# Four stacked graph layers on one core: the order of the heads' small work, the form of one small scaling, and which operand is the weight in the last layer

### What is the reference?

```python
def gat_layer(x, graph, W, b):                     # layer 1, for each of 8 heads
    h = x @ W
    s = jnp.einsum('bnd,bmd->bnm', h, h) * graph
    s = jnp.where(s == 0.0, NEG_INF, s)
    a = jax.nn.softmax(s, axis=2)
    return jnp.einsum('bnm,bmd->bnd', a, h) + b
...
Wh = jnp.einsum('bnf,of->bno', h, W)               # layer 3
e1 = Wh @ a[:F_OUT]
e2 = Wh @ a[F_OUT:]
e = jax.nn.leaky_relu(e1[:, :, None] + e2[:, None, :], negative_slope=ALPHA)
att = jnp.where(adj[None, :, :] > 0, e, NEG)
att = jax.nn.softmax(att, axis=-1)
h_prime = jnp.einsum('bij,bjo->bio', att, Wh)
return jax.nn.elu(h_prime)
```

### What does the change do?

In layer 1 the small work moves to other slots `t`: on TensorE the second part of each half's attention, the spread of the inverse sums and the products for the next unit come a slot earlier; on VectorE the scaling and the adding of the output come a slot earlier, and the inversion of the second half's sums moves from slot 0 of the next unit to slot 7. The high part of the inverse sums is made by a two-tensor instruction in place of a one-tensor one (the second operation, a maximum with the unscaled value, changes nothing as the scale is over 1).

In layer 3 the product has the features (and a column of ones, for the row sums) as the weight and 512 transposed columns as the moving operand; the result, 65 x 512, is copied out and turned back by four transposes for each half. The leaky rectifier is made before the exponent as a sum of a scaled part and a rectified part: one rectifier on ScalarE, one addition on GpSimd, one exponent on ScalarE. The input is staged by DMA, two batches ahead, and the copies of the turned input move from ScalarE to VectorE.

```diff
@@ -1287,18 +1287,17 @@
 
                     if first:
                         return
-                    if t == 0:
-                        attend(u - 1, 0, 4)
-                        if not second:
-                            times_wout(2 * u - 3, q)
+                    if t == 0 and not second:
+                        times_wout(2 * u - 3, q)
+                    if t == 1:
+                        spread_sums(2 * u - 1)
                     if t == 2:
-                        spread_sums(2 * u - 1)
                         times_w(u - 1, 1 - q, 0, second)
-                    if t == 3:
                         turned(u - 1, 1)
                         attend(u - 1, 1, 0)
+                    if t == 3:
+                        attend(u - 1, 1, 4)
                     if t == 4:
-                        attend(u - 1, 1, 4)
                         times_wout(2 * u - 2, 1 - q)
                     if t == 6:
                         times_w(u - 1, 1 - q, 1)
@@ -1311,17 +1310,19 @@
                                 pe.wait_ge(S["gt"], u + 2)
                             pe.wait_ge(S["masked"], NT * u + t + 1)
                             scores(*new)
-                        if t == 6:
-                            spread_sums(2 * u, first)
                         behind(u, q, t, first, second)
                         if not last:
-                            if t == 1:
+                            if t == 0:
                                 g_product(u + 1)
                             if t == 3:
                                 g_transpose(u + 1)
-                        if t == 7:
+                        if t == 5:
+                            spread_sums(2 * u, first)
+                        if t == 6:
                             turned(u, 0, first)
                             attend(u, 0, 0)
+                        if t == 7:
+                            attend(u, 0, 4)
 
                 g_product(0)
                 g_transpose(0)
@@ -1376,7 +1377,7 @@
                         if new:
                             exps(*new)
                             high(new[0], new[2], first and t < 2)
-                        if t == 1 and not last:
+                        if t == 0 and not last:
                             g_high(u + 1)
                         behind(u, q, t, first, second)
 
@@ -1426,8 +1427,8 @@
                         dve.wait_ge(S["r_ps"], i)
                     dve.reciprocal(rinv[:, :], rs[q][:, 4 * half:4 * half + 4]).then_inc(S["rinv32"], 1)
                     dve.wait_ge(S["rinv32"], i + 1)
-                    dve.tensor_scalar(out=r16[:, 0, :], in0=rinv[:, :], scalar1=SUM_SCALE, scalar2=None, op0=ALU.mult)\
-                        .then_inc(S["rinv_hi"], 1)
+                    dve.scalar_tensor_tensor(out=r16[:, 0, :], in0=rinv[:, :], scalar=SUM_SCALE, in1=rinv[:, :],
+                                             op0=ALU.mult, op1=ALU.max).then_inc(S["rinv_hi"], 1)
                     dve.wait_ge(S["rinv_hi"], i + 1)
                     dve.scalar_tensor_tensor(out=r16[:, 1, :], in0=rinv[:, :], scalar=SUM_SCALE, in1=r16[:, 0, :],
                                              op0=ALU.mult, op1=ALU.subtract).then_inc(S["rinv"], 1)
@@ -1457,14 +1458,12 @@
                     if first:
                         return
                     if t == 0:
-                        invert(2 * u - 1, 1 - q, 1)
-                    if t == 1:
                         scale(2 * u - 2, second)
                         if not second:
                             add_h2(2 * u - 3, u - 2, 1)
-                    if t == 3:
+                    if t == 1:
                         copy_sums(2 * u - 1)
-                    if t == 5:
+                    if t == 4:
                         scale(2 * u - 1)
                         add_h2(2 * u - 2, u - 1, 0)
 
@@ -1475,14 +1474,17 @@
                             mask(*new, early=first and t < 2)
                             bias(*new)
                         behind(u, q, t, first, second)
-                        if t == 2 and not last:
-                            g_low(u + 1)
-                        if t == 4:
-                            if not last:
+                        if not last:
+                            if t == 1:
+                                g_low(u + 1)
+                            if t == 3:
                                 g_copy(u + 1, 1 - q)
+                        if t == 3:
                             invert(2 * u, q, 0, first)
+                        if t == 6:
+                            copy_sums(2 * u, first)
                         if t == 7:
-                            copy_sums(2 * u, first)
+                            invert(2 * u + 1, q, 1)
...
-    AHEAD = 3
+    AHEAD = 5
+    SLOPE = 0.2
+    R = D + 1
...
+        Hb = [m.sb(f"Hb{q}", [P, NT, R]) for q in range(2)]
+        Z = m.sb("Z2", [P, NT, N])
+        up = m.sb("up2", [P, 2, N])
+        mx = m.sb("mx2", [P, NT])
...
+        ET = [m.sb(f"ET{h}", [P, NT, HALF]) for h in range(2)]
+        OT = m.sb("OT2", [R, HALF])
...
+        psA = m.ps("psO", [R, HALF])
...
+        psN = psV[:, 0:4 * R].rearrange("p (t r) -> p t r", r=R)
...
+                def stage(b, q):
+                    sp.dma_start(Xb[q][:, :, :], X[:, :, bass.ds(b, 1), :].squeeze(2)).then_inc(staged[q], 16)
...
+                def join(b, q, t):
+                    g = NT * b + t
+                    pool.wait_ge(S["relu"], g + 1)
+                    pool.tensor_tensor(out=Z[:, t, :], in0=Z[:, t, :], in1=up[:, t % 2, :], op=ALU.add)\
+                        .then_inc(S["joined"], 1)
...
-                def attend(b, q, t, early=False):
+                def transpose(b, t, first=False):
                     g = NT * b + t
-                    pe.wait_ge(S["ev0"], g + 1)
-                    pe.wait_ge(S["ev1"], g + 1)
-                    if t == 0 and not early:
-                        pe.wait_ge(S["o1"], b)
-                    for j in range(NT):
-                        last = pe.matmul(psO[:, t, :], ET[:, t % 2, j, :], Hb[q][:, j, :],
-                                         start=(j == 0), stop=(j == NT - 1))
-                    last.then_inc(S["o_ps"], 1)
-
+                    pe.wait_ge(S["exps"], g + 1)
+                    for k in range(2):
+                        if not (first and t == 0):
+                            pe.wait_ge(S[f"ev{k}"], g)
+                        for j in range(4):
+                            end = pe.transpose(psE[k][:, cols(j)], Z[:, t, cols(4 * k + j)], ident[:, :])
+                        end.then_inc(S["transposed"], 1)
+
+                def attend(b, q, half, quarter, early=False):
+
+                    if quarter == 0:
+                        if half:
+                            for k in range(2):
+                                pe.wait_ge(S[f"ev{k}"], NT * (b + 1))
+                        else:
+                            for k in range(2):
+                                pe.wait_ge(S[f"ev{k}"], NT * b + 4)
+                        if not early:
+                            pe.wait_ge(S["ot"], 2 * b + half)
+                    for j in (2 * quarter, 2 * quarter + 1):
+                        last = pe.matmul(psA[:, :], Hb[q][:, j, :], ET[half][:, j, :], start=(j == 0), stop=(j == NT - 1))
+                    if quarter == 3:
+                        last.then_inc(S["o_ps"], 1)
+
+                def turn(i):
+                    pe.wait_ge(S["ot"], i + 1)
+                    for t in range(4):
+                        last = pe.transpose(psN[:, t, :], OT[:, cols(t)], ident[0:R, 0:R])
+                    last.then_inc(S["on_ps"], 1)
+
...
+                def unit(b, q, first=False, ending=False, last=False):
+                    for t in range(NT):
+                        transpose(b, t, first)
+                        if t >= 4:
+                            attend(b, q, 0, t - 4, first)
+                        elif not first:
+                            attend(b - 1, 1 - q, 1, t)
                         if t == 0 and not first:
-                            attend(b - 1, 1 - q, NT - 1)
-                        pe.wait_ge(S["joined"], g + 1)
-                        for k in range(2):
-                            if not (first and t == 0):
-                                pe.wait_ge(S[f"ev{k}"], g)
-                            for j in range(4):
-                                end = pe.transpose(psE[k][:, cols(j)], Z[:, t % 4, cols(4 * k + j)], ident[:, :])
-                            end.then_inc(S["transposed"], 1)
-                        if t:
-                            attend(b, q, t - 1, first)
-                        if not last:
-                            if t in (1, 2):
-                                prepare_x(b + 1, 1 - q, t - 1)
+                            pe.wait_ge(S["o1"], 2 * b - 2)
+                            turn(2 * b - 2)
+                        if not ending:
```

(209 more changed lines are left out.)

151 lines of the change are left out of this document (44 added, 107 removed).

### What does the profiler show before the change?

The page is one execution under the profiler, slowest core; times in us unless marked ns, Lnnn a source line. Parts: engine busy times, 40 slices in busy tenths (PEclk is TensorE's granted clock), DMA queues, the critical chain, the costliest instruction groups (busy, mean ns, idle before and its releaser), DMA issues. The chain is left out here.

```text
span 3650.8 us, 59035 instructions
## 1 busy us (share of the span) xinstructions
PE 2946.2 (81%) x15576; PEld 1652.8 (45%) x15576; DVE 2513.6 (69%) x4393; ACT 2388.5 (65%) x2995; POOL 1828.5 (50%) x982
## 2 busy tenths in 40 slices
PE   8784666666794888888888888888878859986996
PEld 5561111111243555555555555555544534446886
DVE  1347999999527777777777777777758971126777
ACT  1235888888524888888888888888866740014655
POOL 0006999999403777777777777777750010001001
PEclk9667999999756999999999999999999989996777
DMA  3105777778403999989999999999870010000000
GB/s 115 33 17 143 208 207 209 204 202 211 117 0 51 179 172 174 175 170 176 174 171 175 174 172 174 171 174 176 170 133 1 0 48 0 0 1 1 1 0 24
DMA packets 1133242, 429.06 MB, mean 118 GB/s; under 512 B 1095872, under 2 KB 1096960, under 8 KB 1132544
## 3 DMA queue, kind: packets, MB, share of 16 engines
q1 hardware_dynamic: 1133184, 428.34, 55.5%
HBM read 155.54 MB, written 4.19 MB: 44 GB/s over the span
## 5 line engine op out<-in xcount | busy, mean ns | idle before, releaser
L1192 POOL TENSOR_TENSOR Ln<-Z,Hn 128x1024 f16<-128x1024 f32 x512 | 1092.4, 2134 | 431.7 <-ACT Hn L1351 431.6
L1400 DVE CUSTOM_DVE_ANT_0 Z<-psS,neg 128x1024 f32<-128x1024 f32 x512 | 625.5, 1222 | 293.1 <-PE psS L1237 275.1
L1341 ACT ACTIVATE Z<-Z,nb,TS 128x1024 f32<-128x1024 f32 x512 | 631.5, 1233 | 205.7 <-DVE nb L1410 205.7
L713 POOL TENSOR_TENSOR X<-elu,cc 128x1024 f32<-128x1024 f32 x256 | 609.9, 2424 | 40.8 <-DVE elu L775 17.9
L1351 ACT ACTIVATE Hn<-Z 128x1024 f16<-128x1024 f32 x512 | 541.2, 1057 | 53.2 <-ACT Z L1341 42.2
L1237 PE MATMUL psS<-XT,GT 128*128 (+1 forms) x2048 | 522.2, 383 | 3.7 <-DVE GT L1421 2.1
L1253 PE MATMUL psAtt<-EH,XP 128*128 128x512 f16 x1024 | 393.3, 384 | 0.0
L1254 PE MATMUL psAtt<-EL,XP 128*128 128x512 f16 x1024 | 392.1, 383 | 0.0
L796 ACT ACTIVATE elu<-v,aggP 128x1024 f32<-128x1024 f32 x256 | 294.1, 1149 | 90.2 <-DVE v L767 83.1
L730 PE MATMUL psB<-BS,SEL 128*128 (+1 forms) x512 | 162.8, 401 | 235.3 <-DVE v L767 217.5
L767 DVE SCALAR_TENSOR_TENSOR v<-hT,aggP,psB 128x1024 f32<-128x1024 f32 x256 | 325.6, 1272 | 25.7 <-PE psB L730 25.6
(11 more groups left out here) (298 smaller groups left out, 5186.4 us busy)
## 6 DMA issues: line engine op xcount, KB each, us to landing
cc<-coef_rows SPq DMA_DIRECT2D x512, 256.0 KB, 4.1
adjT<-in_adjT SPq DMA_DIRECT2D x2, 4096.0 KB, 19.7
EH<-Hn SPq DMA_TRANSPOSE x512, 3.3
EL<-Ln SPq DMA_TRANSPOSE x512, 3.3
adjn<-in_adj SPq DMA_DIRECT2D x8, 512.0 KB, 3.6
xTi<-in_xT SPq DMA_DIRECT2D x4, 512.0 KB, 8.0
xT_batch<-in_xT SPq DMA_DIRECT2D x8, 256.0 KB, 3.7
coef_rows<-cT SPq DMA_DIRECT2D x8, 256.0 KB, 2.9
```

The lines of the kernel that those rows point to most:

```text
L713: pool.tensor_tensor(out=y[:, k, :], in0=el[:, k, :], in1=cc[:, k, :], op=ALU.mult)\
L1192: pool.tensor_tensor(out=Ln[:, r, :], in0=Z[:, r, :], in1=Hn[:, r, :], op=ALU.subtract)\
L1341: act.activation(Z[:, r, :], Z[:, r, :], ACT.Exp, bias=nb[:, r:r + 1], scale=TS[q][:, 0:1], accum_out=rs[q][:, t:t + 1]).then_inc(S["exps" ...
L1400: dve.tensor_tensor_reduce(out=Z[:, r, :], in0=psS[t % 2][:, :], in1=neg[:, t, :], scale=1.0, scalar=LOWEST, op0=ALU.add, op1=ALU.max, acc ...
```

### How long did it take before?

| what | value |
|---|---|
| time, median of three runs (lowest to highest) | 3644.66 us (3636.52 to 3648.1) |
| the profiled execution: time, span | 3652.59 us, 3650.8 us |
| busy over the span: TensorE, VectorE, ScalarE, GpSimd | 81%, 69%, 65%, 50% |
| layer 1's low parts on GpSimd, first to last start | 1167.0 to 2708.8 us, 512 tiles |
| layer 3's attention products on TensorE, first to last start | 3331.2 to 3622.8 us, 1024 products |

### What was predicted before the run?

Layer 1 was taken as bounded by the DMA queues near 22 us a unit, layer 3 by ScalarE together with TensorE. 3645 - 96 (layer 1) - 50 (layer 3) gave 3500 us, range 3430 to 3570.

### Faster or slower?

New time over old: 0.9715, so faster.

The kernel after takes 3544.01 us (median of four, 3541.82 to 3548.16) against 3646.38 us before (median of four, 3636.52 to 3648.2): a ratio of 0.9715, 95% interval 0.9697 to 0.9732, so 102 us less. The forecast was 3500 us within 3430 to 3570.

A forecast was written before the change was run, and what follows sets the result against it.

The forecast's parts named there:

- both terms: Layer 1: 1.5 us in each of 64 units, 96 us; layer 3: about 6 us of 36.5 a batch, 50 us.
- The wait in layer 1 that the order would take away: Layer 1, before the output product: TensorE stands 24.2 us of 200, 2.9 us a unit; most should go.
- The end near 22 us a unit that the DMA queues set: Layer 1: queues already busy 0.91 put an end near 22 us a unit; 22.7 us expected, from 24.2.
- The cheap two-tensor form: Layer 1, VectorE: scaling four numbers, 1204 ns twice a unit, should take a fraction in the two-tensor form.
- The products of the last layer: Layer 3, TensorE: 128 products of 512 columns cost 57 us, replacing 148 us of 64-column ones; turning back adds 10 us.
- the 80 us that the forecast said would go from TensorE: Layer 3: TensorE time saved by the 512-column products, after about 10 us of turning back.
- The gain in the last layer: Layer 3: ScalarE and TensorE become the limit; about 6 us of 36.5 a batch gained, 50 us in all.
- GpSimd's addition: Layer 3: joining moves from VectorE (77.9 us) to GpSimd; 64 full-width additions take an estimated 164 us of 292.

### Why the forecast held, and which of its steps did not

The 102 us come from two places, shown apart: the new order of layer 1's small work alone made the kernel 76 us faster (3567.4 us against 3643.4), the new last layer alone 22 us (3621.0 us). The main cause is the order. The forecast had 96 and 50 us: its total was inside the range, with both terms too high.

**The wait in layer 1 that the order would take away: right.** The forecast read 24.2 us in 200 that TensorE stood before the output product, for VectorE's adding of the previous output, and said that doing the adding a slot or two sooner removes it. It fell to 1.4 us, and with the new order alone to 1.3; layer 1's tiles took 80 us less in the trace. That the order made the gain is shown; that it did so through this wait is read from the traces, as the moves were not tried one by one. The wait was 2.9 us a unit, and a unit got only 1.2 us shorter: new waits took up the rest, among them one of 8.4 us in 200 for transposed parts.

**The end near 22 us a unit that the DMA queues set: right in kind, and it cut the gain.** The forecast said that not all of the wait could be won, as the queues were busy 0.91 of the stage. Forecast 22.7 us and 96 us won, measured 22.9 us and 76. After the change the queues are busy 0.96; that is about 22 us of each unit, as 0.91 was of the longer unit before. Leaving out half of each low part's transfer took a unit from 22.9 to 22.35 us and the time down to 3508.7; leaving out 48 us of TensorE's work in a 1200 us window won nothing (3542.8 us against 3544.0), nor did a TensorE that never waits for a low part (3544.7). These are single runs, and the 35 us of the first are far outside the 6 us over which the kernel after varies. So the queues cost 0.55 us a unit. With the queues busy only 0.72 something else holds the unit at 22.35, and what that is stays open. The 22.7 us was a choice between 22 and 24.2, and that it lies so near is in part luck, as it also counted on a cheaper scaling that saved nothing.

**The cheap two-tensor form: wrong.** The forecast gave it a fraction of the old form's 1204 ns. It took 1268 ns, and alone it changed the time by nothing that shows (ratio 0.9988, interval 0.9968 to 1.0007). The old mean was already no price of a four-column scaling but in large part a stand behind GpSimd's subtraction of 2.13 us (it ranged from 170 to 2134 ns), and the new form stands likewise. Nor did it matter: with both parts made on GpSimd, and VectorE freed of 26 us in 200, the time was 3544.8 us.

**The products of the last layer: mis-sized.** The forecast priced 128 products of 512 columns like those of layer 2, 95.1 us for 215, so 57 us. But the 215 were records, and a full-precision product leaves two: 256 records came, in 123.5 us. At the full clock a tile's share takes what it took before, 1.90 us then and 1.88 now. A row of the timeline of the kernel before, then one of the kernel after, both at a granted clock of 1.00:

```profile
3432.34 1.90 PE L2094 MATMUL add_psO<-add_Hb,add_ET 128*128 128x64 f32 x16
```

```profile
3369.50 1.88 PE L2134 MATMUL add_psO<-add_ET,add_Hb 128*65 128x512 f32 x4
```

The products took 148.2 us before in nearly all of the layer and 123.5 after, with the clock up in between; the 80 us that the forecast said would go from TensorE were not in them.

**The gain in the last layer: right in sign, for another reason, and half the size.** Forecast 50 us, from 6 us in each of eight batches with ScalarE and TensorE as the limit; measured 22 alone. The tiles took 57 us less, 7 a batch, so that term came out near, but not by its reason: TensorE's work stayed (its busy time times its granted clock is 208 us, before 218) and its clock went from 0.79 to 0.96. ScalarE was no limit, busy 168.90 of the tiles' 238 us, where TensorE was busy 217.00. The forecast said nothing of the clock, so that its gain a batch came out near was luck, and nothing of the ends of the layer. From the end of the layer norm to the first transpose went from 25.9 to 41.0 us, and from the last transpose to the kernel's end from 31.5 to 40.2, 24 us given back. The layer norm's last instruction before, then after:

```profile
3297.85 1.55 POOL L195 TENSOR_TENSOR X<-X,var 128x512 f32<-128x512 f32 x1 [1.00 <-DVE var L168]
```

```profile
3222.36 1.55 POOL L195 TENSOR_TENSOR X<-X,var 128x512 f32<-128x512 f32 x1 [1.00 <-DVE var L168]
```

Part of the first end is shown: with the second batch prepared behind the first batch's features, where the change put it ahead, the first mask came 10.9 us sooner and the kernel took 3531.7 us.

**Why the clock stays up was not settled.** TensorE's mean granted clock over the last layer's tiles was 0.79 before and 0.96 after. Preparing each batch a tile sooner in the old layer left it at 0.76 and the time as it was; moving the joining of the two exponents to GpSimd in the old layer left it at 0.74 and cost 31 us; cutting the new layer's products into pieces of 64 columns kept it at 0.96, with 9 us more that are not clear of noise. So neither of those two moves alone explains it, and the width of these products at most a small part. The narrower weight (65 columns for 128), the rectifier before the exponent and the scores made two batches ahead were not tried by themselves.

**GpSimd's addition: right.** An estimated 164 us for 64 additions; they took 2362 ns each, 150.9 us, and GpSimd is busy 64% of the tiles' stretch (152.08 of 238 us).

### What carries over to other kernels?

Where an engine stands before a product for a result that a neighbour could have made a slot sooner, move the small work, and read beforehand how busy the next engine and the transfer queues are, since the gain ends there. Before pricing an instruction by its mean, set it beside the other engines' timeline: a mean of 1.2 us for four columns was a wait. Before pricing matmuls by a row, count the records that one of them leaves; and when a stage is rebuilt with a deeper lookahead, price its start and its end by themselves. Before forecasting a gain on TensorE, read the granted clock of the stage.

### What was not expected of the hardware?

Eight products of 64 columns, each with its 128x128 weight (16 records), took 1.90 us at full clock, and two products of 512 columns (4 records) 1.88 us: for full-precision operands the swap of weight and moving operand bought next to no TensorE time in these rows. And TensorE at 97% busy in its window of layer 1, with half of each low part's transfer left out, was not what held the stage: with 8 matmuls a unit taken away as well, the unit stayed at 22.34 us.

In the last layer before, the granted clock went down while the engine was busy throughout. Three windows of the kernel before, with TensorE's busy time first and the granted clock third from the end:

```profile
3445.00:3450.00 5.00, 3.40 (x30) 3.19 (x31) 4.82 (x13) 5.00 (x8) 0.21 (x1) 1.00 0.00 0
3450.00:3455.00 5.00, 5.00 (x44) 4.87 (x44) 5.00 (x12) 3.25 (x5) 2.69 (x2) 0.98 0.00 0
3455.00:3460.00 5.00, 5.00 (x23) 4.86 (x22) 1.32 (x5) 2.75 (x4) 0.00 (x0) 0.50 0.00 0
```

TensorE is busy 3.40 of 5 us at the full clock, then 5.00 of 5 us twice, and within that the clock goes from 2.4 to 1.2 GHz (0.50). Being busy throughout is not by itself what lowers it: in the middle of the new last layer TensorE is busy 15.00 of 15 us and stays at 1.00.

```profile
3400.00:3415.00 15.00, 15.00 (x77) 8.87 (x75) 10.34 (x21) 9.94 (x12) 10.96 (x5) 1.00 0.00 0
```

What makes the difference is open.
